# A selective scan over twelve layers: softplus by max and min, with its pieces and the turned copies dealt out anew

## What was changed

Softplus becomes max(v, min(ln(1 + exp v), 20)). VectorE adds the bias as it reads v out of psD, ScalarE takes exp into e_v and ln(1 + e_v) into both psD banks, and VectorE takes the min and the max; ScalarE's two reads of each half and GpSimd's sum are gone. The two banks are counted as two further uses (ln_...) in the order of the shared banks. All turned copies are on ScalarE. The norm product and the residual sum are on GpSimd, as are the gains (gw), the diagonals and the negation; the reciprocal deviation goes to an SBUF tile, and the product with z to yz, which shares the tile sq. hE has one buffer for each of the four groups instead of three slots, so that a carried state is read where the last segment left it and is no longer saved. The tables AT and DO have new values.

```diff
 STRIP = 32
+FAR = 20.0
...
-    return v == 1 and (w == 3 or w == 1 and k % 2 == 0)
+    return False
...
-        a_conv = sb("a_conv", [P, H2, T])
-        a_dt = sb("a_dt", [P, H2, T])
+        e_v = sb("e_v", [P, H2, T])
+        rstd = sb("rstd", [P, T])
...
-        hE = sb("hE", [P, SLOTS, H2, T, 4])
+        hE = sb("hE", [P, GROUPS, H2, T, 4])
         hT = sb("hT", [P, SLOTS, 2, 2, C])
         pick = sb("pick", [P, GROUPS, STRIP, BLKS])
-        state = sb("state", [P, GROUPS, H2, 4])
+        minus = sb("minus", [P, 1])
         y_save = sb("y_save", [P, TB, C])
         y_out = sb("y_out", [P, TB, C])
+        yz = sq
 
         psA = ps("psA", [P, H2, T])
         psT = ps("psT", [P, 2, T])
         psY = ps("psY", [P, TB, C])
-        psD = [ps(f"psD{k}", [P, T]) for k in range(2)]
+        psDD = ps("psD", [P, 2, T])
+        psD = [psDD[:, k, :] for k in range(2)]
...
+        def wait_softplus(eng, j, par, kind, q, known=None):
+
+            for e in range(H2):
+                name = f"ln_{kind}{q}{e}"
+                if bank_of(j, par, name) != known:
+                    wait_freed(eng, j, par, name)
...
-                if m % 4 == 1:
-                    _, qp, kp, _ = place(i, q, m, 5)
-                    if qp % 2 == 0:
-                        save_states(i, qp, kp)
...
-                nc.scalar.activation(positive, psD[bank][:, :], ACT.Relu, bias=bias)
-                nc.scalar.activation(size, psD[bank][:, :], ACT.Abs, bias=bias).then_inc(psd_free[bank], 1)
...
                     if t == DO[f"log{c}"]:
                         bank = bank_of(j, par, f"var{c}")
                         wait_use(act, j, f"var{c}")
-                        nc.scalar.activation(psD[bank][:, :], psD[bank][:, :], ACT.Ln, bias=eps[:, :]
-                                             ).then_inc(log_done, 1)
+                        wait(act, rstd_done, 2 * j + c)
+                        wait(act, xn_done, 2 * j + c)
+                        nc.scalar.activation(rstd[:, :], psD[bank], ACT.Ln, bias=eps[:, :]
+                                             ).then_inc(psd_free[bank], 1)
                     if t == DO[f"rstd{c}"]:
-                        bank = bank_of(j, par, f"var{c}")
-                        wait(act, log_done, 2 * j + c + 1)
-                        nc.scalar.activation(psD[bank][:, :], psD[bank][:, :], ACT.Exp, scale=-0.5
-                                             ).then_inc(rstd_done, 1)
+                        wait_freed(act, j, par, f"var{c}")
+                        nc.scalar.activation(rstd[:, :], rstd[:, :], ACT.Exp, scale=-0.5).then_inc(rstd_done, 1)
...
+                        value = (xf[:, q] if q < 2 else xb[:, q - 2]) if kind == "conv" else delta[:, q % 2]
                         if t == DO[f"exp_{kind}{q}"]:
                             wait_freed(act, j, par, f"{kind}{q}0", f"{kind}{q}1")
-                            nc.scalar.activation(size[:, :, :], size[:, :, :], ACT.Exp,
-                                                 scale=-1.0).then_inc(exp_done, 1)
+                            wait(act, sp_ready, count)
+                            nc.scalar.activation(e_v[:, :, :], value, ACT.Exp).then_inc(exp_done, 1)
                         if t == DO[f"log_{kind}{q}"]:
                             wait(act, exp_done, count + 1)
-                            nc.scalar.activation(size[:, :, :], size[:, :, :], ACT.Ln,
-                                                 bias=1.0).then_inc(sp_ready, 1)
+                            for e in range(H2):
+                                name = f"ln_{kind}{q}{e}"
+                                wait(act, psd_free[bank_of(j, par, name)], nth_in_bank(j, name))
+                            nc.scalar.activation(psDD[:, :, :], e_v[:, :, :], ACT.Ln, bias=1.0).then_inc(sp_ready, 1)
...
+                if t == DO["gw"]:
+                    wait_use(pool, j, "bias1")
+                    rows_w = w[par][:, W_PROJ:W_PROJ + H2 * C].rearrange("p (h c) -> p h c", h=H2)
+                    nc.gpsimd.tensor_tensor(rows_w, rows_w,
+                                            w[par][:, W_G:W_G + H2].unsqueeze(2).broadcast_to([P, H2, C]),
+                                            ALU.mult).then_inc(gw_done, 1)
+                if t == DO["diag"]:
+                    wait(pool, d_done, 2 * SEGS * j)
+                    wait(pool, w_loaded[par], loads(j, par, 16))
+                    nc.gpsimd.tensor_tensor(diagD[:, :, :], ident.unsqueeze(1).broadcast_to([P, H2, P]),
+                                            w[par][:, W_D:W_D + H2].unsqueeze(2).broadcast_to([P, H2, P]),
+                                            ALU.mult).then_inc(diag_done, 1)
+                for c in range(2):
+                    if t == DO[f"new{c}"]:
+                        wait(pool, res_loaded, 16 * (2 * j + 2 - c))
+                        wait_freed(pool, j, par, f"back{c}0", f"back{c}1")
+                        nc.gpsimd.tensor_tensor(x_res[:, :, :], x_res[:, :, :], yz[:, :, :],
+                                                ALU.add).then_inc(x_new, 1)
+                    if t == DO[f"norm{c}"]:
+                        wait(pool, rstd_done, 2 * j + c + 1)
+                        wait(pool, sq_done, 2 * j + c + 1)
+                        nc.gpsimd.tensor_tensor(xc[:, :, :], xc[:, :, :],
+                                                rstd[:, :].unsqueeze(1).broadcast_to([P, H2, T]),
+                                                ALU.mult).then_inc(xn_done, 1)
...
-                    if t == DO[f"add_conv{q}"]:
-                        wait(pool, sp_ready, SOFTPLUSES * j + 2 * q + 1)
-                        nc.gpsimd.tensor_tensor(xd, xd, a_conv[:, :, :], ALU.add).then_inc(sp_done, 1)
-                    if t == DO[f"add_dt{q}"]:
-                        wait(pool, sp_ready, SOFTPLUSES * j + 2 * q + 2)
-                        nc.gpsimd.tensor_tensor(delta[:, q % 2, :, :], delta[:, q % 2, :, :], a_dt[:, :, :],
-                                                ALU.add).then_inc(sp_done, 1)
...
-                ip, qp, kp = same_slot(i, q, m // 4)
+                k = m // 4
                 if m % 4 == 0:
-                    wait(dve, turned, 8 * groups_before(ip, qp, kp) + 8)
-                if m % 4 == 0 and qp % 2 == 0:
-                    wait(dve, state_saved, (ip * 2 + qp // 2) * GROUPS + kp + 1)
-                elif m % 4 == 0 and q % 2:
-                    wait(dve, state_saved, (i * 2 + q // 2) * GROUPS + m // 4 + 1)
-                out = hE[:, slot_of(q, m // 4), :, :, m % 4]
+                    wait(dve, turned, 8 * groups_before(*before(i, q), k) + 8)
+                end = T - 1 if q == 1 else 0
+                out = hE[:, k, :, :, m % 4]
                 for h in range(H2):
                     wait(dve, dA_ready, 2 * g + 1 + h)
-                    initial = state[:, m // 4, h, m % 4:m % 4 + 1] if q % 2 else 0.0
+                    initial = hE[:, k, h, end, m % 4:m % 4 + 1] if q % 2 else 0.0
...
+                            dve.tensor_tensor(yz[:, h, :], psD[bank], z[:, c, h, :],
+                                              ALU.mult).then_inc(psd_free[bank], 1)
+                for q in range(SEGS):
+                    for kind in ("conv", "dt"):
+                        count = SOFTPLUSES * j + 2 * q + (kind == "dt")
+                        value = (xf[:, q] if q < 2 else xb[:, q - 2]) if kind == "conv" else delta[:, q % 2]
+                        at = W_CB[q // 2] if kind == "conv" else W_DTB
+                        for e in range(H2):
+                            name = f"{kind}{q}{e}"
+                            if t == DO[name]:
+                                bank = bank_of(j, par, name)
+                                wait_use(dve, j, name)
+                                if kind == "conv":
+                                    wait(dve, u_done, SEGS * (j - 1) + q + 1)
+                                    wait(dve, d_done, 2 * (SEGS * (j - 1) + q + 1))
+                                else:
+                                    wait(dve, u_done, SEGS * j + q - 1)
+                                    wait(dve, dA_ready, 2 * (j * STEPS + (q - 1) * N))
+                                dve.tensor_scalar(value[:, e, :], psD[bank], w[par][:, at + e:at + e + 1], None,
+                                                  ALU.add).then_inc(psd_free[bank], 1)
+                        if t == DO[f"max_{kind}{q}"]:
+                            wait(dve, sp_ready, count + 1)
+                            for e in range(H2):
+                                dve.scalar_tensor_tensor(out=value[:, e, :], in0=psD[e], scalar=FAR,
+                                                         in1=value[:, e, :], op0=ALU.min, op1=ALU.max
+                                                         ).then_inc(psd_free[e], 1)
```

(76 more changed lines are left out.)

57 lines of the change are left out of this document (12 added, 45 removed), and 32 rows, old and new, of tables (AT, DO).

## The program it belongs to

```python
def _ssm(x, dbc_w, dtp_w, dtp_b, A_log, Dp):
    A = -jnp.exp(A_log)
    dbc = jnp.einsum('bld,ed->ble', x, dbc_w)
    delta, Bm, Cm = jnp.split(dbc, [DT_RANK, DT_RANK + D_STATE], axis=-1)
    delta = jax.nn.softplus(jnp.einsum('blr,dr->bld', delta, dtp_w) + dtp_b)
    dA = jnp.exp(delta[..., None] * A)
    dBu = delta[..., None] * Bm[:, :, None, :] * x[..., None]
    # step: h = dA_t * h + dBu_t; y = sum over n of h * C_t    (D_STATE = 16)
    ...
    return y + x * Dp

def _block(x, p):
    ...
    xn = (x - mu) / jnp.sqrt(var + LN_EPS) * ln_g + ln_b
    xp = jnp.einsum('bld,ed->ble', xn, pw) + pb
    z = jax.nn.silu(xp)
    xf = jax.nn.softplus(jnp.einsum('bld,ed->ble', xp, cfw) + cfb)
    x1 = _ssm(xf, dbcw, dtpw, dtpb, alog, dp)
    xr = xp[:, ::-1, :]
    xb = jax.nn.softplus(jnp.einsum('bld,ed->ble', xr, cbw) + cbb)
    x2 = _ssm(xb, dbcw, dtpw, dtpb, alog, dp)[:, ::-1, :]
    return x1 * z + x2 * z + skip
```

## Baseline

| what | before |
|---|---|
| time, median of 3 runs | 19710.41 us (19688.53 to 19712.8) |
| the profiled execution's own time, its span | 19717.4 us, 19715.4 us |
| mean granted TensorE clock | 0.931 of full speed |
| states scanned, VectorE | 12288 scans, 7536.4 us with a carried state, 7162.4 us from zero |
| decay rows, ScalarE | 12288 of 713 ns, 8742.8 us |
| du, GpSimd | 6144 of 2382 ns, 14446.8 us |
| reads of softplus sums out of psD, ScalarE, five groups | 3072, 2181.7 us |
| norm product, VectorE | 192 of 1193 ns, 229.1 us |
| residual sum, VectorE | 384 of 671 ns, 257.6 us |
| state saves, ScalarE | 768 of 215 ns, 164.9 us |
| gains, diagonals, negation, ScalarE | 96.3, 66.0 and 27.2 us |

### One profiled run, no edit

How to read it: one execution, slowest core, us unless ns; L and a number is a source line. 1 busy time by engine, 2 the same in 40 slices (tenths; PEclk the granted TensorE clock), 3 DMA queues, 4 the chain that set the end, 5 groups by cost and what they waited for, 6 DMA issues and landing times. The chain is left out here.

```text
span 19715.4 us, 402750 instructions
## 1 busy us (share of the span) xinstructions
PE 17165.9 (87%) x117033; PEld 9563.8 (49%) x117033; DVE 17194.0 (87%) x16357; ACT 17723.7 (90%) x30673; POOL 17111.3 (87%) x7300
## 2 busy tenths in 40 slices
PE   7888888888888888888888888888888888888886
PEld 4444444444444444444444444444444444444443
DVE  7888888888888888888888888888888888888897
ACT  7999999999999989999999989999899999999895
POOL 7888888888888888888888888888888988888894
PEclk9999999999999999999999999999999999999998
DMA  4444444444344433344343434444343444444443
GB/s 138 129 127 129 127 126 130 127 127 125 129 128 128 127 126 126 125 130 130 126 128 126 130 126 126 128 130 127 123 130 128 127 129 126 127 127 128 126 128 105
DMA packets 1502687, 2507.10 MB, mean 127 GB/s; under 512 B 345552, under 2 KB 345952, under 8 KB 1486688
## 3 DMA queue, kind: packets, MB, share of 16 engines
q1 hardware_dynamic: 1500128, 2477.15, 39.8%
HBM read 2337.97 MB, written 146.99 MB: 126 GB/s over the span
## 5 line engine op out<-in xcount | busy, mean ns | idle before, releaser
L790 POOL TENSOR_TENSOR du<-u,bB 128x1024 f32<-128x1024 f32 x6144 | 14446.8, 2382 | 1193.0 <-DVE hE L845 1185.0
L450 PE MATMUL psT<-const,hE 128*128 128x128 f32 x49152 | 8106.2, 296 | 1965.8 <-ACT hT L617 1372.7
L660 ACT ACTIVATE psA<-delta,negA 128x512 f32<-128x512 f32 x12288 | 8742.8, 713 | 875.8 <-DVE hE L845 713.0
L450 PEld LDWEIGHTS psT<-const,hE 128*128 128x128 f32 x49152 | 5642.6, 148 | 6529.7 <-ACT hT L617 3451.1
L845 DVE TENSOR_TENSOR_SCAN hE<-psA,du 128x512 f32<-128x512 f32 x6144 | 7162.4, 1210 | 1500.7 <-ACT psA L660 1100.0
L845 DVE TENSOR_TENSOR_SCAN hE<-psA,state,du 128x512 f32<-128x512 f32 x6144 | 7536.4, 1271 | 801.1 <-ACT psA L660 752.0
L617 ACT ACTIVATE hT<-psT 128x512 f32<-128x512 f32 x9984 | 6117.9, 613 | 452.9 <-PE psT L450 446.3
L478 PE MATMUL psY<-hT,pick 128*32 128x256 f32 x49152 | 4335.6, 426 | 192.7 <-ACT hT L617 174.1
L478 PEld LDWEIGHTS psY<-hT,pick 128*32 128x32 f32 x49152 | 1364.1, 150 | 2704.3 <-issue 1517.2
L567 PE MATMUL psD<-xp,w 128*128 128x512 f32 x3072 | 1693.3, 635 | 1.8 <-ACT xp L736 1.7
L824 DVE TENSOR_SCALAR hT<-psT 128x512 f32<-128x512 f32 x2304 | 1532.2, 665 | 60.3 <-PE psT L450 55.6
(11 more groups left out here) (114 smaller groups left out, 11203.5 us busy)
## 6 DMA issues: line engine op xcount, KB each, us to landing
bB<-b_rows SPq DMA_DIRECT2D x6144, 256.0 KB, 3.5
pick<-c_rows SPq DMA_DIRECT2D x1536, 256.0 KB, 3.8
w<-w_in SPq DMA_DIRECT2D x96, 1047.0 KB, 4.9
xc<-x_layers SPq DMA_DIRECT2D x192, 512.0 KB, 4.2
x_res<-x_layers SPq DMA_DIRECT2D x192, 512.0 KB, 5.2
x_layers<-x_res SPq DMA_DIRECT2D x192, 512.0 KB, 5.2
b_rows<-rows SPq DMA_DIRECT2D x384, 32.0 KB, 3.1
c_rows<-spread SPq DMA_DIRECT2D x384, 32.0 KB, 3.1
```

Source lines behind the costliest of these rows:

```text
L450: return pe.matmul(out, data, ident, start=start, stop=stop, is_transpose=True, skip_group_check=True)
L660: nc.scalar.activation(psA[:, h, :], delta[:, q % 2, h, :], ACT.Exp, scale=negA[par][:, h, n:n + 1]).then_inc(dA_ready, 1)
L790: nc.gpsimd.tensor_tensor(du[:, s % 4, :, :], u[:, q % 2, :, :], bB[:, ring, :].unsqueeze(1).broadcast_to([P, H2, T]), ALU.mult).then_inc( ...
```

## On the chip

Change in run time: -4.5%.

The kernel after takes 18817.39 us (median of 4 runs, 18803.63 to 18831.84) against 19711.46 us beside it: ratio 0.955, 95% interval 0.9536 to 0.9563, 894 us less. The profiled execution took 18831.84 us with a span of 18830.1 us, and the mean granted TensorE clock was 0.966, where it was 0.931.

A forecast was written before the change was run, and what follows sets the result against it. No engine is full; lockstep waits, mainly VectorE's for ScalarE, bound the kernel. Buffers 250 plus lighter ScalarE queue 450 gives 700 us less; with some coming back as TensorE waits, 550 is taken off: 19160 us, range 18750 to 19700.

The forecast's parts named there:

- What bounds the kernel: Around the change: no engine full, all four 87 to 90% busy in lockstep; VectorE waits mainly for ScalarE, 1852 us.
- ScalarE's queue: ScalarE loses 2182 us of softplus reads and some 350 us of small work, gains 1412 us of copies: net minus 1120.
- VectorE's queue: VectorE gives back copies (1532 us), norm and residual (487 us), gets 2060 us of softplus passes: stays at about 17240 us.
- GpSimd's: GpSimd drops 768 sums of 2.38 us, gets 384 passes of that size and small ones: minus 720 us.
- TensorE unchanged: TensorE's work was forecast not to change, so that only waits can shrink.
- Four state buffers: VectorE's waits for TensorE turning old states: buffers take most of 306 us, counted as 250 us.
- A quarter of VectorE's 1852 us of waits: VectorE's waits for ScalarE's decay rows: ScalarE's lighter queue takes perhaps a quarter, counted as 450 us.
- 150 us given back by TensorE's waits for turned copies: Turned copies all queue on ScalarE, so TensorE waits for them; 700 us of gain is cut to 550.
- The strongest other way: Log fills both shared PSUM banks; 768 softpluses each stall the lockstep 0.67 us: 20225 us; chance of slower 0.17.

## Looking back

### Why the prediction was right, and where its terms were off

The main cause of the 894 us is an exchange of work between ScalarE and VectorE, which hand each other a row and a scan in every half step: ScalarE, the engine that was behind, got 781 us less to do, and VectorE got no more. The new softplus takes 3072 reads of PSUM off ScalarE. That makes room there for all turned copies, and their leaving VectorE makes room for its new bias adds and maxima. The moves need each other. On the kernel before, the copies alone cost 557 us (20263 us); moving half of the reads on top of that won back 492 us (19771 us), with 894 us more on VectorE. On the kernel after, with the copies dealt out as before, it took 19624 us, so 807 of the 894 us were gone. From before to after VectorE's busy time is the same to 6 us, and its wait for ScalarE's decay rows falls from 1852 to 1065 us. ScalarE's lighter load by itself is not the whole: with 802 us of idle passes (passes whose result nothing reads) put on ScalarE, the kernel after gave up 341 of the 894 us. Another 110 us are what four state buffers gave alone; the rest is taken up under what stays open.

The points of the prediction, one by one:

- **What bounds the kernel**: no engine full, lockstep of ScalarE and VectorE, VectorE waiting mainly for ScalarE. This held. The run with 561 us more on GpSimd, which took 18809 us, shows that GpSimd's load does not set the time.
- **ScalarE's queue, forecast 1120 us shorter**: its busy time became 781 us shorter. The forecast added up the durations of rows, but neighbouring passes overlap (by 0.11 and 0.17 us in the timeline after), and the runs give each move less than its rows. On the kernel before, taking over the 2304 copies cost ScalarE 1032 us and not 1412; with the copies there, dropping half of the 3072 reads gave 770 us and not 1091; dropping the state saves gave 64 us and not 165. Twice 770 less 1032 plus 64, plus at most the 190 us of gains, diagonals and negations, makes about 760 us, an estimate near to the 781 us.
- **VectorE's queue, forecast unchanged at 17240 us**: 17189 us.
- **GpSimd's, forecast 720 us shorter**: 749 us. With 561 us of it put back, the time did not change.
- **TensorE unchanged**: its busy time fell by 625 us with the same instructions, while the mean granted clock rose from 0.931 to 0.966 of full speed. It is a mean over stretches at two levels, 2.4 and 1.2 GHz: of 800 slices of 1 us the clock was below 0.9 in 110 before (from 8500 us on) and in 54 after (from 8950 us on), and in each such stretch it went down to 0.5. One of the falls after came at 10131 us, in a stop of TensorE of 3.3 us, and the clock was at its upper level again at 10138 us. The clock was 0.96 or above in all runs with the new softplus and order but the one that overfilled VectorE (0.936). What the clock is worth was not isolated.
- **Four state buffers, forecast to take most of 306 us, 250 in the sum**: in the kernel after these waits are down to 0.3 us. But put alone into the kernel before, the buffers left 37 of the 306 us, added 132 us of waits for decay rows, and gave 110 us. The 250 us were too large by about two.
- **A quarter of VectorE's 1852 us of waits, 450 us**: this is the term that was most mis-sized. The waits fell by 787 us, 42%. The prediction kept it to a quarter because softplus now crosses between the engines twice more and VectorE's new pieces sit between its scans. But VectorE's busy time did not grow, as the new pieces took the room of the copies. That VectorE had been waiting at such places anyway is argued, not shown.
- **150 us given back by TensorE's waits for turned copies**: did not come. TensorE's wait for copies fell from 1913 us (1373 on ScalarE's, 541 on VectorE's) to 1716 us. The waits before, and the one after:

```profile
PE psT L450 <- ACT hT L617: 1372.7, 2157, 3.4
PE psT L450 <- DVE hT L824: 540.6, 705, 1.5
```

```profile
PE psT L453 <- ACT hT L612: 1715.5, 2589, 1.5
```

- **The strongest other way**, the log holding both PSUM banks and stalling each of 768 softpluses by 0.67 us: VectorE waited 7 us in all for the log, and ScalarE's decay rows 77 us for VectorE's pass behind it, against 515 us feared. What came instead, and was not foreseen, is 300 us of waits for the backward convolution's sums.

550 us were forecast and 894 measured, inside the range of 18750 to 19700 us but only 67 us from its lower end. The direction and the mechanism were right and the sum was not: the waits for decay rows gave 337 us more than its term, the 150 us of charge did not come, and the buffers gave 140 us less than theirs. ScalarE's relief was taken too large (1120 for 781 us) and its worth too small (a quarter for 42%), and that these two errors partly offset each other is luck.

How one side's work counts depends on who is behind. Put into the kernel after, 802 us of ScalarE work cost 341 us; 2474 us of VectorE work cost 2220 us (with GpSimd slowed as well); 561 us of GpSimd work cost nothing. In the kernels below, the time stood 1203 to 1987 us above the longer of the two queues. Among those with the old order the gap is smaller the further the two are apart; among those with the new order it is so but for the last row:

| kernel | ScalarE busy | VectorE busy | time | time less the longer |
|---|---|---|---|---|
| before | 17724 | 17194 | 19711 | 1987 |
| before, copies on ScalarE | 18756 | 15991 | 20263 | 1507 |
| the same, half of the reads on VectorE | 17986 | 16885 | 19771 | 1785 |
| after | 16943 | 17189 | 18817 | 1628 |
| after, 802 us on ScalarE | 17745 | 17250 | 19159 | 1414 |
| after, copies as before | 16178 | 18421 | 19624 | 1203 |
| after, 2474 us on VectorE | 17229 | 19662 | 21038 | 1376 |

From before to after, the longer queue fell by 535 us and the gap by 359 us. (The kernel before with the new order alone, 22737 us, is far outside, 4750 us above its longer queue.) This is a way to read the runs, found after them, and not itself tested.

What stays open: at equal loads of ScalarE and VectorE (17745 and 17250 against 17724 and 17194 us) the kernel after is still 550 us faster than the kernel before. 110 us of it are what the state buffers gave alone, and GpSimd's lighter load is as good as excluded, since 561 us of load put on it cost nothing. Of the other 440 us the traces locate a part. The loop over pairs of items has 46 turns. In the kernel before, at each of its 45 returns, ScalarE stands still for 3.0 to 3.6 us with no releaser in the profile ("issue"), 145 us in all. VectorE's next scan waits 3.3 to 3.9 us for the row behind it each time, 158 of its 1852 us of waits. The sum, and one such place in the timeline:

```profile
ACT psA L660 <- issue: 144.8, 45, 3.6
```

```profile
8585.05 0.69 ACT L660 ACTIVATE psA<-delta,negA 128x512 f32<-128x512 f32 x1 [3.14 <-issue]
...
8585.78 2.34 DVE L845 TENSOR_TENSOR_SCAN hE<-psA,du 128x512 f32<-128x512 f32 x2 [3.44 <-ACT psA L660]
```

In the kernel after, stops of this length are on TensorE and at 23 returns:

```profile
PE psY L481 <- issue: 77.4, 23, 3.6
```

With the idle passes put back on ScalarE a single one is left (3.9 us), and with the state buffers alone on the kernel before they are all there (156 us). If VectorE's waits behind these stops count in full, some 150 of the 440 us lie there, which is an estimate. Why an engine stops there, and why the new program has fewer stops, no run shows. The remaining 290 us or so lie in the order made for this placement, in the kind of pieces that stand ahead of decay rows, or in TensorE's higher clock. No run separated these.

### What to carry to other kernels

Where two engines hand work back and forth at every step, look at both queues and move work in pairs: the room that one move makes on the engine that is behind can be filled with what relieves the other, and a move made alone can lose (here 557 us). Don't take the sum of a queue's rows for the change of its busy time, as neighbouring passes overlap: here a read of about 0.71 us that went gave 0.50 us. Test an engine's worth by loading it with idle passes: here the price per us was 0.43 on ScalarE and 0 on GpSimd, though they stood at 90 and 87% busy. A wait removed at one releaser can come back at the next, so price it by running it alone. And look for stops without a releaser at the turns of a loop; a change elsewhere can move or remove them.

### What the runs showed of the hardware

A 128 x 512 product on VectorE with both inputs in SBUF took 0.64 us at best, 1.88 us at the median and 2.81 us at worst, while GpSimd was busy 80% of the span. These are 1536 idle passes put into the kernel after, from one tile:

```profile
L817 DVE TENSOR_TENSOR idle_out<-ones x1536: 640/1876/2812, 99.7 to 20784.9; 128x512 f32<-128x512 f32 x192
```

At the end of the same run, where GpSimd has nothing left to do, products or sums of the same width with both inputs in SBUF took 0.68 to 0.69 us, with hardly any spread:

```profile
L1172 DVE TENSOR_TENSOR bands<-half_sums x32: 682/684/693, 20823.3 to 20869.8; 128x512 f32<-128x512 f32 x32
```

So the delay comes with GpSimd at work. It goes both ways: a pass that began while a du ran took 2.11 us, and one that began just ahead of a du took 0.67 us, and the du 2.73 us in place of 2.38:

```profile
9998.78 5.17 POOL L744 TENSOR_TENSOR du<-u,bB 128x1024 f32<-128x1024 f32 x2
9999.61 2.11 DVE L817 TENSOR_TENSOR idle_out<-ones 128x512 f32<-128x512 f32 x1
...
10027.43 0.67 DVE L817 TENSOR_TENSOR idle_out<-ones 128x512 f32<-128x512 f32 x1
10027.59 2.73 POOL L744 TENSOR_TENSOR du<-u,bB 128x1024 f32<-128x1024 f32 x1 [0.83 <-DVE hE L823]
```

VectorE passes of the same width with one input in PSUM took 0.66 to 0.73 us on average in this run, and GpSimd's du went from 2386 to 2455 ns on average. The Trainium skill, "GPSIMD Engine Reference", section "1. Specifications", lists the SBUF interfaces of GpSimd as shared with VectorE, with contention for instructions that have two SBUF inputs; this spread of 0.64 to 2.81 us agrees with it. ScalarE's idle passes took 637 ns on average alone and 638 ns two in a row. GpSimd's 128 x 512 product took 1.04 us, less than half of the 2.38 us of its 1024-wide one.
